# Second layers of two-layer experts issued ahead of their gates, and the end of a state loop in halves

## The edit

The switch stage issues 16 first layers ahead (22 before), the mask stage 10 (14), the logits stage 12 (16). In the switch and logits stages the routing's exponential on ScalarE and the transposes on TensorE stand earlier in program order. The mask and logits stages use four output banks instead of two. In the switch stage the last gate copy is left out, so that the gates are taken from `cnt`; the probability products come after the early first layers, in banks 2 and 7, and the bias products come at `BIAS_AT`, inside the alternation of layers, so that second layers start without the kept gates. In the state scan the last product is shared between GpSimd (first half) and VectorE (second half), and the last summing, gating and output projection of sequence 1 go by halves.

```diff
-EARLY = {"switch": 22, "mask": 14, "logits": 16}
-GATES_AFTER = {"switch": 8, "mask": 6, "logits": 10}
-ROUTED_AFTER = {"switch": 4, "mask": 8, "logits": 6}
-FIRST_COUNTED = 12
+EARLY = {"switch": 16, "mask": 10, "logits": 12}
+GATES_AFTER = {"switch": 5, "mask": 6, "logits": 8}
+ROUTED_AFTER = {"switch": 2, "mask": 8, "logits": 5}
+FIRST_COUNTED, BIAS_AT = 12, 6
...
-        const_bank = [chip.psum[:, n] for n in (0, 1, 2, 0, 1, 2)]
+        out_bank = [chip.psum[:, n] for n in ((0, 1) if switch else (0, 1, 2, 7))]
+        n_out = len(out_bank)
+        const_bank = [chip.psum[:, n] for n in (2, 7, 2, 7, 2, 7)]
...
+            kept, gates = chip.gate_rows[name], cnt if switch else r["rows"]
...
-                if h == 0 and q >= 2:
-                    pe.wait_ge(s["scaled"], q - 1)
+                if h == 0 and q >= n_out:
+                    pe.wait_ge(s["scaled"], q - n_out + 1)
...
+                if n >= 2:
+                    pe.wait_ge(s["const_sb"], n - 1)
                 if n >= NCH:
-                    pe.wait_ge(s["const_sb"], n - NCH + 1)
-                    rows, weights = chunk(r["rows"][0:e2], c), chip.w(name + "_b2", rows=e2)
+                    rows, weights = chunk(cnt[0:e2], c), chip.w(name + "_b2", rows=e2)
...
                 pe.wait_ge(s["rows_f"], 1)
-                for n in range(NCH):
-                    constant(n)
                 pe.wait_ge(s["total"], 1)
...
                 for n in range(FIRST_COUNTED, early):
                     first(n)
-                pe.wait_ge(s["rows_sb"], 1)
-                for n in range(NCH, 2 * NCH):
+                pe.wait_ge(s["thr"], 1)
+                for n in range(NCH):
                     constant(n)
-                pe.wait_ge(s["const_sb"], 2 * NCH)
...
+                if switch and n == BIAS_AT:
+                    pe.wait_ge(s["rows_sb"], 1)
+                    for m in range(NCH, 2 * NCH):
+                        constant(m)
                 for m in (n, n + 1):
                     second(m)
...
-                nc.vector.tensor_copy(r["rows"][0:e2, :], cnt[:, :]).then_inc(s["rows_sb"], 1)
...
+                    if b < NB - 1 or k == 0:
+                        add_up(b, n_s // 2 - 1, k)
+
+            for half in range(2):
+                if half == 0:
+                    pe.wait_ge(s["prod"], n_s * NB + 2)
+                else:
+                    pe.wait_ge(s["last_prod"], 1)
+                nc.tensor.matmul(y_bank[:, half], chip.w("ident"), pr[:, 1, 512 * half:512 * half + 512], start=False,
+                                 stop=False, skip_group_check=True).then_inc(s["last_summed"], 1)
             for b, c in bc:
-                pe.wait_ge(s["yo"], b + 1)
+                pe.wait_ge(s["yo"], 1)
+                if b:
+                    pe.wait_ge(s["last_yo"], min(c + 1, 2))
...
+            product(1, n_s // 2 - 1, 0)
+            product(1, n_s // 2 - 1, 1, 512)
...
+            nc.vector.tensor_tensor(pr[:, 1, 512:MAIN], hst[:, 1, 512:MAIN], cs[:, 1, 512:MAIN], ALU.mult
+                                    ).then_inc(s["last_prod"], 1)
             first_output(1)
-            gated(1)
+            for half in range(2):
+                v.wait_ge(s["last_summed"], half + 1)
+                nc.vector.tensor_tensor(main(u[:, 1], half), y_bank[:, half], main(z[:, 1], half), ALU.mult
+                                        ).then_inc(s["last_yo"], 1)
```

More of the change, by code:

```diff
@@ L673, in experts2 @@
         s = {x: chip.stage_sem(name + "_" + x) for x in
-             ("d", "exp", "gap", "weights", "gates", "rows", "rows_f", "rows_sb", "total", "first", "act", "second", "zero",
+             ("d", "exp", "gap", "weights", "gates", "rows", "rows_f", "rows_sb", "total", "first", "act", "second", "zero", "thr",
               "scaled", "added", "const", "const_sb", "written", "done", "step")}
@@ L707, in _ @@
         def _(sp):
-            kept = chip.gate_rows[name]
+            kept, gates = chip.gate_rows[name], cnt if switch else r["rows"]
             for c in range(NCH):
                 sp.wait_ge(s["rows_sb"], 1 if switch else c + 1)
-                sp.dma_start(kept[:, c * CH:(c + 1) * CH], r["rows"][0:e2, c * CH:(c + 1) * CH]).then_inc(s_kept[c], 16)
+                sp.dma_start(kept[:, c * CH:(c + 1) * CH], gates[0:e2, c * CH:(c + 1) * CH]).then_inc(s_kept[c], 16)
             for n, (c, first_e, end_e) in enumerate(GATE_GROUPS):
@@ L741, in second @@
                 q, c, e, h = unit(n)
-                if h == 0 and q >= 2:
-                    pe.wait_ge(s["scaled"], q - 1)
+                if h == 0 and q >= n_out:
+                    pe.wait_ge(s["scaled"], q - n_out + 1)
                 pe.wait_ge(s["act"], n + 1)
                 for b in range(NB):
-                    last = nc.tensor.matmul(pa[64 * b:64 * b + 64, q % 2, 0:CH], second_w(e, h),
+                    last = nc.tensor.matmul(out_bank[q % n_out][64 * b:64 * b + 64, 0:CH], second_w(e, h),
                                             hs[:, n % ring, b, :], start=(h == 0), stop=(h == hc - 1),
@@ L832, in _ @@
                     route_weights(chip, r, s)
-                if switch and n == FIRST_COUNTED:
-                    for m in range(NCH):
-                        const_sb(m)
                 hidden_act(n)
             if switch:
-                for m in range(NCH, 2 * NCH):
+                for m in range(NCH):
                     const_sb(m)
@@ L843, in _ @@
                         hidden_act(m + early)
+                if switch and n == BIAS_AT:
+                    for m in range(NCH, 2 * NCH):
+                        const_sb(m)
                 if kind == "mask" and n + 2 + early == n_units:
@@ L878, in _ @@
                 v.wait_ge(s["total"], 2)
-                steps.settle(v, nc.vector.tensor_scalar(thr[:, :], pc[0:e2, 1, 0:1], -1.0, float(CAPACITY), ALU.mult, ALU.add))
-                steps.settle(v, nc.vector.scalar_tensor_tensor(cnt[:, :], cnt[:, :], thr[:, :], r["rows"][0:e2, :],
-                                                               ALU.is_le, ALU.mult))
-                nc.vector.tensor_copy(r["rows"][0:e2, :], cnt[:, :]).then_inc(s["rows_sb"], 1)
+                nc.vector.tensor_scalar(thr[:, :], pc[0:e2, 1, 0:1], -1.0, float(CAPACITY), ALU.mult, ALU.add).then_inc(s["thr"], 1)
+                v.wait_ge(s["thr"], 1)
+                nc.vector.scalar_tensor_tensor(cnt[:, :], cnt[:, :], thr[:, :], r["rows"][0:e2, :],
+                                               ALU.is_le, ALU.mult).then_inc(s["rows_sb"], 1)
             else:
@@ L898, in gated @@
                     nc.vector.copy_predicated(chunk(picked, c), gs[:, c, e].bitcast(mybir.dt.uint32),
-                                              pa[:, q % 2, 0:CH]).then_inc(s["scaled"], 1)
+                                              out_bank[q % n_out][:, 0:CH]).then_inc(s["scaled"], 1)
                     return
@@ L902, in gated @@
                     v.wait_ge(s["added"], q - 1)
-                nc.vector.scalar_tensor_tensor(ge[:, q % 2], pa[:, q % 2, 0:CH], col(e, hc), gs[:, c, e],
+                nc.vector.scalar_tensor_tensor(ge[:, q % 2], out_bank[q % n_out][:, 0:CH], col(e, hc), gs[:, c, e],
                                                ALU.add, ALU.mult).then_inc(s["scaled"], 1)
@@ L912, in finish @@
                 v.wait_ge(s["scaled"], n_e * (c + 1))
+                v.wait_ge(s["const_sb"], NCH + c + 1)
                 steps.settle(v, nc.vector.tensor_tensor(y, y, chunk(bias, c), ALU.add))
@@ L1480, in mamba @@
                  "dt_pos", "dt_done", "dt_done1", "log_done1", "u1", "high", "rem", "rem1", "low", "mid", "parts", "parts1", "aexp", "a", "dp", "u", "b_spread", "c_spread", "da", "dbx", "scan",
-                 "c_sb", "prod", "summed", "ones", "first_bc", "first_spread", "first_sb", "yo", "wout", "wout_sb", "wlin", "r1", "n1", "up", "up_sb",
+                 "c_sb", "prod", "last_prod", "last_summed", "last_yo", "summed", "ones", "first_bc", "first_spread", "first_sb", "yo", "wout", "wout_sb", "wlin", "r1", "n1", "up", "up_sb",
                  "down", "r2", "h", "step")
@@ L1584, in _ @@
                         spread_c(b + 1, 0, k)
-                    add_up(b, n_s // 2 - 1, k)
+                    if b < NB - 1 or k == 0:
[7 more added lines that the diff above has]
+                                 stop=False, skip_group_check=True).then_inc(s["last_summed"], 1)
             for b, c in bc:
-                pe.wait_ge(s["yo"], b + 1)
+                pe.wait_ge(s["yo"], 1)
+                if b:
+                    pe.wait_ge(s["last_yo"], min(c + 1, 2))
                 nc.tensor.matmul(pb[64 * b:64 * b + 64, c, 0:CH], chip.w("a3_wout"), chunk(u[:, b], c),
@@ L1719, in _, with product @@
             pool.wait_ge(s["u1"], 1)
+            def product(b, i, k, n=MAIN):
+                g = n_s * b + k
+                pool.wait_ge(s["scan"], 2 * i + g + 1 + 2)
+                pool.wait_ge(s["c_sb"], 2 * i + g + 1 + 1)
```

(17 more changed lines are left out.)

## What the kernel has to compute

```python
# L0 ffn, "switch": one expert of 8 per token, capacity C = 321, hidden size 256
probs = softmax(x @ gate_w + gate_b); idx = argmax(probs); prb = probs[idx]
pos = (cumsum(one_hot) * one_hot).sum(-1) - 1; kept = pos < C
y = (relu(x @ w1[idx] + b1[idx]) @ w2[idx] + b2[idx]) * (prb * kept)
y = nan_to_num(y, nan=0.0, posinf=1e4, neginf=-1e4)
# L1 ffn, "mask": two of 8 experts, gate 1 each, hidden size 128
mask = one_hot(top_k(x @ Wg + bg, 2)).sum(-2)
out = einsum('ted,te->td', gelu(x @ W1 + b1) @ W2 + b2, mask)
# L3 ffn, "logits": two of 8 experts, softmax over their two logits, hidden size 128
combine = (one_hot(topk_idx) * softmax(topk_vals)[..., None]).sum(axis=1)
out = einsum('ted,te->td', relu(x @ W1 + b1) @ W2 + b2, combine)
# L3 attn, state scan: 128 inner features, 16 states
h = dA_t * h + dBx_t; y = einsum('bds,bs->bd', h, c_t)
y = y + Dp * xc; y = (y * silu(z)) @ W_out.T
```

## The kernel as it stood

| what | value |
|---|---|
| median of 3 runs | 570.93 us (570.61 to 571.52) |
| profiled execution, its own time | 568.65 us |
| its span | 566.9 us |
| TensorE busy | 472.1 us (83%) |
| VectorE busy | 316.3 us (56%) |
| ScalarE busy | 277.4 us (49%) |
| GpSimd busy | 131.0 us (23%) |

### One profiled run, no edit

One profiled execution on the slowest core, in us unless ns is written; L12 is line 12 of the kernel. 1 busy time (PEld: TensorE's weight loads), 2 busy tenths in 40 slices (PEclk: granted clock), 3 DMA queues, 4 the chain that ended last, 5 costly groups with the idle time before them and its releaser, 6 DMA issues. The chain is left out here.

```text
span 566.9 us, 6249 instructions
## 1 busy us (share of the span) xinstructions
PE 472.1 (83%) x2008; PEld 222.9 (39%) x2008; DVE 316.3 (56%) x446; ACT 277.4 (49%) x393; POOL 131.0 (23%) x100
## 2 busy tenths in 40 slices
PE   3989999998899898787999976577776877798895
PEld 2355544443464442334543533122222332354331
DVE  0052440245535435573337579899996999646254
ACT  1074577550362761613570695465552655175830
POOL 0000100000000048100200002566662666300077
PEclk9999889998999999995999999699997999998999
DMA  8920009300000192200000200000000000000391
GB/s 285 420 89 1 1 9 215 80 1 0 2 0 1 42 212 50 99 0 0 1 1 0 76 0 0 0 1 0 0 0 1 0 0 0 0 1 1 88 217 35
DMA packets 13153, 27.33 MB, mean 48 GB/s; under 512 B 1392, under 2 KB 11392, under 8 KB 12232
## 3 DMA queue, kind: packets, MB, share of 16 engines
q1 hardware_dynamic: 12732, 26.94, 16.7%
q10 hardware_dynamic: 396, 0.07, 0.1%
HBM read 26.28 MB, written 0.72 MB: 48 GB/s over the span
## 5 line engine op out<-in xcount | busy, mean ns | idle before, releaser
L1727 POOL TENSOR_TENSOR a3pr<-a3hst,a3cs 128x1024 f32<-128x1024 f32 x32 | 75.3, 2354 | 51.7 <-DVE a3hst L1805 36.4
L1556 PE MATMUL psum<-a3pr,small 128*128 128x512 f32 x128 | 63.3, 617 | 24.0 <-POOL a3pr L1727 24.0
L1805 DVE TENSOR_TENSOR_SCAN a3hst<-a3da,a3h,psum 128x1024 f32<-128x1024 f32 x32 | 75.1, 2347 | 4.2 <-DVE psum L1801 0.2
L1679 ACT ACTIVATE a3cs<-psum 128x1024 f32<-128x1024 f32 x32 | 32.7, 1023 | 46.2 <-POOL a3pr L1727 34.0
L860 POOL TENSOR_TENSOR h<-h,f1ge 128x342 f32<-128x342 f32 x24 | 20.4, 850 | 140.7 <-DVE f1ge L903 138.0
L215 ACT ACTIVATE sq<-psum 128x342 f32<-128x342 f32 x30 | 13.6, 455 | 74.2 <-PE psum L164 72.7
L820 ACT ACTIVATE f0hs<-psum,f0slab 128x684 f32<-128x684 f32 x48 | 37.8, 828 | 21.7 <-PE psum L737 21.6
L199 PE MATMUL psum<-small 128*128 128x342 f32 x134 | 43.2, 462 | 1.4 <-PEq L665 1.4
L1556 PEld LDWEIGHTS psum<-a3pr,small 128*128 128x128 f32 x128 | 21.9, 189 | 55.3 <-POOL a3pr L1727 39.6
L1801 DVE TENSOR_TENSOR psum<-a3u,psum 128x1024 f32<-128x1024 f32 x32 | 38.7, 1209 | 5.1 <-PE psum L1540 4.7
L737 PE MATMUL psum<-xl,f0slab 64*128 64x342 f32 x192 | 38.2, 517 | 2.5 <-ACT f0hs L820 1.2
(11 more groups left out here) (337 smaller groups left out, 772.9 us busy)
## 6 DMA issues: line engine op xcount, KB each, us to landing
f0gs<-f_gate_rows SPq DMA_DIRECT2D x10, 342.0 KB, 9.2
f1gs<-f_gate_rows SPq DMA_DIRECT2D x10, 342.0 KB, 9.7
f3gs<-f_gate_rows SPq DMA_DIRECT2D x10, 342.0 KB, 9.3
xt<-x_dram SPq DMA_DIRECT2D x2, 1152.0 KB, 8.3
f0slab<-f_slab_dram SPq DMA_DIRECT2D x1, 1804.0 KB, 18.8
xt<-x_dram SPq DMA_DIRECT2D x2, 896.0 KB, 12.4
f2slab<-f_slab_dram SPq DMA_DIRECT2D x1, 1350.0 KB, 5.6
f1slab<-f_slab_dram SPq DMA_DIRECT2D x1, 1032.0 KB, 24.1
```

Of the source, the lines that this page charges most:

```text
L1556: last = nc.tensor.matmul(y_bank[:, half], chip.w("ident"), pr[:, k, 512 * half:512 * half + 512], start=False, stop=False, skip_group_che ...
L1679: nc.scalar.activation(cs[:, k], c_at, ACT.Copy).then_inc(s["c_sb"], 1)
L1727: nc.gpsimd.tensor_tensor(pr[:, k], hst[:, k], cs[:, k], ALU.mult).then_inc(s["prod"], 1)
L1805: nc.vector.tensor_tensor_scan(hst[:, k], da[:, k], b_at[k], h0[:, b, bass.ds(2 * i + k, 1)], ALU.mult, ALU.add).then_inc(s["scan"], 1)
```

## Expected

Expert stages were taken as bound by ScalarE's first layers, then TensorE's alternation, then GpSimd's additions (mask, logits). Gains of 1.5 (switch), 4.4 (mask and logits) and 1.2 us (state loop) sum to 7.1, giving 563.9 us, range 561.5 to 566.5.

## Timing with the edit

Change in run time: -1.3%.

The changed kernel took 562.96 us (median of 4 runs, 562.49 to 563.50) against 570.77 us before (4 runs, 569.35 to 571.52). The ratio is 0.9871, interval 0.9853 to 0.9890, so 6.3 to 8.4 us were gained; 563.9 us had been forecast.

The account below looks back on a forecast made before the run.

Parts of the forecast that it names:

- The step that carries the sum: Mask and logits stages: second layers start about 3.6 us earlier, four more experts give back 1.4 us; gain 4.4 us together.
- the strongest way to slower: Mask and logits stages: gates, not TensorE, release the first multiplies, so these start as before; 574.4 us, chance of slower 0.04.
- what the extra banks are for: Logits stage: transfers move about 1.7 us ahead, and four output banks cover the rest of the gates' lateness.
- the 2.2 us forecast for it: Mask stage: gain from starting second layers about 3.6 us earlier, less 1.4 us given back; the same for the logits stage.
- the switch stage, forecast at 1.5 us: Switch stage: 16 pairs and the bias insertion end near 128.3 instead of 129.8; gain 1.5 us.
- The start of the alternation: Switch stage: fewer first layers and constants out of the routing start alternating layers at about 84.0 instead of 91.8.
- the bias products put into the alternation: Switch stage: inserting them among the 16 pairs of 2.65 us was put at 1.9 us.
- the state loop's end, forecast at 1.17 us: State loop: the last product took 2.34 us; half of it on GpSimd saves 1.17 us.
- gating by halves brings nothing: State loop: halving the gating brings nothing more, as TensorE's output products of the first sequence stand in front anyway.
- the 7.1 us forecast: Whole kernel: sum of the gains, 1.5 + 4.4 + 1.2 us, all on the serial path of stages.

## Afterwards

### Why the time came out as forecast, though three steps of it did not

**The main cause: second layers that start earlier in the mask and logits stages.** These two parts put alone into the old kernel took 563.39 us against 570.26 us (ratio 0.9872, 0.9833 to 0.9912), the whole change 562.96 us against 570.77 us. Alone, the mask stage's part gives 0.9951 and the logits stage's 0.9946, about 2.8 and 3.1 us; the state loop's 0.9972, 1.6 us; the switch stage's 0.9989, not told from nothing. The four add to 8.1 us, with intervals of more than 1 us to either side for each; the whole change has 7.4 to 7.8 us.

**The step that carries the sum held.** It was said that each of the two stages starts its second layers 3.6 us earlier and gives back 1.4 us, as four more experts pass at 1.325 us, the rhythm of alternating first and second layers on TensorE, and not at GpSimd's 0.985 us. At full clock the mask stage's second layers came 11.39 us behind its first layer instead of 14.99 (3.6 us). The logits stage's came after 14.16 us instead of 17.58 (3.4 us), with a granted clock of 0.87 and 0.86 in its first 12 us. GpSimd's additions then filled 27.0 us instead of 25.7 in the logits stage (1.3 us given back). The logits stage shrank by 2.0 us, from 47.3 to 45.3 us, the mask stage by 3.0 us at full clock, from 47.82 to 44.82 us; with two output banks, as before, it still shrank by 2.25 us, to 45.57 us. In the profiled execution of the changed kernel it shrank by 1.95 us only, because the granted clock stood at 0.86 in its first 12 us.

**The gates were in time.** That they release the first multiplies was the strongest way to slower. It did not happen: both stages' first multiplies were released by TensorE. In the changed kernel's trace the third pair's multiply waited for a transfer in each stage. GpSimd's idle time ahead of that pair was 1.12 us in the mask stage and 1.80 us in the logits stage, instead of 0.81 us; the next idle times were shorter in turn.

**Wrong: what the extra banks are for.** They were to cover gates that land late. With two banks again the late gates cost nothing, and GpSimd's last addition ended as early as with four (40.58 and 40.57 us behind the stage's first layer), yet the mask stage took 45.57 us instead of 44.82. TensorE works in program order, and with four banks it is rid of its last second layers earlier. So the next norm starts its first two chunks 2.0 us earlier, and ScalarE is free for the third chunk when that is centred. The next stage begins 4.25 us behind the last addition (228.31 to 232.56 us) instead of 4.98 in the old kernel (229.72 to 234.70) and 4.99 in the changed one with two banks. That is the 0.7 us by which the mask stage beat the 2.2 us forecast for it; the logits stage has no norm behind it and gains nothing by its banks.

**Wrong: the switch stage, forecast at 1.5 us, gained nothing by the time the next stage began.** The start of the alternation was right, 83.2 us for 84.0 (18.4 us behind the stage's first layer, for 18.7). The term that was mis-sized is the bias products put into the alternation: priced at 1.9 us, they cost 9.23 - 2 x 2.65 = 3.93 us. Of this 2.29 us are the products themselves, and 1.64 us are the granted clock, which was 1.00 in the 4 us of the insertion and 0.66 in the 5 us behind it. All four traces with the insertion have this fall behind it, two pairs taking 9.18 to 9.23 us; with the bias products put eight units later the fall moved from 95 to 107 us with them and cost the same, with the gates' transfers over. In the four traces without the insertion the same bias products stand just ahead of the alternation, and two of the four have a fall behind them there (the first pair took 4.20 and 4.13 us instead of 2.65), two have none. So such products are often followed by a fall, not always.

The other falls moved too. In the traces without the insertion one stands at 134 to 137 us, behind a wait of TensorE for VectorE's combining; in the old kernel it cost 1.6 us (the last 48 second layers took 8.72 us, 7.12 us after the change). In the traces with the insertion there is none behind that wait. Instead two of these have one at 150 us, in the row attention, which then took 40.5 and 40.6 us instead of 38.9, and the other two have one at 83 us, behind the probability products at the start of the alternation. With one trace for each kernel it is open what decides between the two. From the switch stage's first layer to the mask stage's, traces without the change took 121.5 to 124.3 us and traces with it 121.6 to 121.9.

Of the clock, the Trainium skill (TensorE: Matmul & The Clock Gate, Part 1: The HAM clock gate) says that "the default state is throttled, and activity releases the throttle". The trace before agrees behind TensorE's wait of 2.64 us, where the granted clock was 0.57 for 4 us; after the change the same wait, 2.63 us, left it at 1.00. In the insertion the profile counts TensorE busy for 3.90 of 4.00 us, so its busy share would not have told of the fall. These products use only 16 rows of weights and wait for ScalarE in between; which of the two lets the clock fall was not tried.

**Half wrong: the state loop's end, forecast at 1.17 us, measured 1.38 us, for another reason.** Half of a product that took 2.34 us was to save 1.17 us. It took 1.77 us, because VectorE's half, 0.69 us long, started 0.04 us ahead and GpSimd seems to have begun when it ended: 482.89 + 0.69 = 483.58, and 484.70 - 483.58 = 1.12 us, about half of 2.34. That saved 0.57 us. It was also said that gating by halves brings nothing, since the output products of the first sequence stand in front of those of the second. It brought the other 0.8 us, by the rows, as no run has one half of this edit without the other: the first half is gated in time for output products of the two sequences, in different column halves, to overlap, and the twelve products' starts span 2.1 us instead of 2.9. With this part alone in the old kernel the stretch is 32.82 instead of 34.20 us and the time 569.13 us against 570.26 us.

The Trainium skill (SBUF — State Buffer, Who interferes with whom, and 🔬 SBUF: two separate sides) has the port pair shared by VectorE and GpSimd as an exclusive lock between a VectorE instruction with two SBUF inputs and a GpSimd instruction that reads SBUF: whichever starts first holds it to its end. The trace agrees in both directions: GpSimd's half lasted as if it had begun when VectorE's ended, and the 16-column multiply of VectorE that followed took 1.23 us, to 484.73 us, just past the end of GpSimd's half at 484.70 us. Before the change it stood just ahead of GpSimd's product and took 0.15 us.

So the sum came near in part by luck. The forecast was 1.5 us too high in the switch stage, 0.8 us too low in the mask stage, 0.2 us too low in the state loop and 0.2 us too high in the logits stage. By the stretches that leaves 6.4 us of the 7.1 us forecast. The medians say 7.4 to 7.8 us, with an interval from 6.3 us, and where the rest lies is in no trace. The same holds of the mask and logits stages put alone into the old kernel: they measured at least 5.0 us, and their stretches, compared at like clock, show 3.0 + 2.0 = 5.0 us and no more. No run tells the earlier exponential and transposes of the logits stage from its fewer first layers.

### What to carry to other kernels

An in-order engine can be given work that does not need a late operand (here second layers, which need no gates) before that operand arrives; count what is given back, too: of 3.6 us won at the start, 1.3 to 1.4 us went as pairs at TensorE's rhythm instead of GpSimd's. Extra output banks paid here, by 0.75 us, where a norm stood behind the last second layers in TensorE's order, and not where nothing did. A few narrow products inserted into a dense stretch can cost more than their length, here 3.93 us for 2.29: read the granted clock behind them as well. Halves of a product shared between VectorE and GpSimd ran here one after the other; price them so unless a trace shows them side by side.

### What the runs showed that was not expected

- Three bias products of 2.36 us with TensorE busy 3.90 of 4.00 us were followed by 5 us at a mean granted clock of 0.66, in two placements alike, and 1.64 us were lost each time beyond their own length. Ahead of the alternation the same products were followed by a fall in two traces of four.
- VectorE's and GpSimd's halves of one product took 0.69 and 1.77 us side by side, 1.81 us from the first start to the last end; the whole took GpSimd 2.34 us.
- Stretches that the change leaves alone, from the mask stage's end to GpSimd's last product, took 250.36 to 252.08 us from one profiled execution to the next, more than the state loop's part is worth.
